# Reordering VectorE's bank evictions and ScalarE's squares and roundings in a recurrent layer with gated mixing

**Trace summary.** How to read it: one execution, slowest core, us unless ns; L and a number is a source line. 1 busy time by engine, 2 the same in 40 slices (tenths; PEclk the granted TensorE clock), 3 DMA queues, 4 the chain that set the end, 5 groups by cost and what they waited for, 6 DMA issues and landing times.

```text
span 1200.7 us, 21458 instructions
## 1 busy us (share of the span) xinstructions
PE 1176.4 (98%) x7016; PEld 1027.6 (86%) x7016; DVE 911.1 (76%) x1859; ACT 679.3 (57%) x1466; POOL 579.5 (48%) x629
## 2 busy tenths in 40 slices
PE   6899999999999999999999999999999999999998
PEld 5788888888888888888888888888888888888886
DVE  8867877778877778777778777788777787777874
ACT  7655555654566555556555565555565555655553
POOL 2644455535444545455454545454554445553534
PEclk9999999999999999999999999999999999999999
DMA  5111110111101111101111001111011111011000
GB/s 195 36 44 54 44 54 18 44 52 48 48 20 51 44 52 44 52 17 52 44 52 44 33 37 44 52 44 52 17 52 44 52 44 45 25 44 52 26 35 36
DMA packets 29796, 55.39 MB, mean 46 GB/s; under 512 B 2384, under 2 KB 3024, under 8 KB 29776
## 3 DMA queue, kind: packets, MB, share of 16 engines
q1 hardware_dynamic: 28800, 54.53, 12.5%
q10 hardware_dynamic: 976, 0.60, 0.2%
HBM read 38.35 MB, written 16.78 MB: 46 GB/s over the span
## 4 chain that ended last, share of the span: by engine, by line
PE 72%; DVE 19%; issue 7%; ACT 1%; DVEq 0%; POOL 0%; POOLq 0%; ACTq 0%
PE f_ps L1222 43%; DVE mix L916 8%; PE y_ps L1222 8%; PE s_ps L1460 6%; PE a_ps L1222 4%; DVE act L916 3%; DVE g L1043 3%; PE x_ps L1399 2%; PE f_ps L1256 2%; PE b_ps L1429 2%; DVE xkT_lo L832 2%; DVE ypick L1005 1%; PE a_ps L1394 1%; PE b_ps L1366 1%; PE a_ps L1366 1%
## 5 line engine op out<-in xcount | busy, mean ns | idle before, releaser
L1005 DVE TENSOR_TENSOR ypick<-x_ps,pick 128x256 f32<-128x256 f32 x192 | 80.8, 421 | 210.9 <-PE x_ps L1399 210.8
L419 POOL TENSOR_TENSOR v_lo<-v,v_hi 128x512 fp32r<-128x512 f32 x64 | 82.6, 1291 | 200.7 <-ACT v_hi L528 200.7
L434 POOL TENSOR_TENSOR actT_lo<-act,actT_hi 128x512 fp32r<-128x512 f32 x64 | 92.1, 1440 | 171.5 <-ACT actT_hi L661 170.4
L528 ACT ACTIVATE turn<-a_ps 128x256 f32<-128x256 f32 x192 | 73.1, 381 | 173.7 <-PE a_ps L1394 173.7
L1222 PE MATMUL f_ps<-xkT_hi,wfk_lo 128*128 128x256 f32 x512 | 151.6, 296 | 0.0
L1222 PE MATMUL f_ps<-xkT_lo,wfk_hi 128*128 128x256 f32 x512 | 144.6, 283 | 0.0
L1222 PE MATMUL f_ps<-xkT_hi,wfk_hi 128*128 128x256 f32 x512 | 144.5, 282 | 0.0
L916 DVE SCALAR_TENSOR_TENSOR mix<-xt,rest_mu,mix 128x256 f32<-128x256 f32 x128 | 142.3, 1152 | 0.8 <-ACT mix L528 0.8
L440 POOL TENSOR_TENSOR o<-o,g 128x512 f32<-128x512 f32 x62 | 85.5, 1379 | 98.2 <-DVE o L1056 98.2
L1222 PE MATMUL f_ps<-wr_hi,xrT_lo 128*128 128x512 f32 x256 | 112.6, 440 | 0.0
L1222 PE MATMUL f_ps<-wv_hi,xnT_lo 128*128 128x512 f32 x256 | 108.2, 423 | 4.0 <-DVE g L1043 1.1
(11 more groups left out here) (206 smaller groups left out, 3454.8 us busy)
## 6 DMA issues: line engine op xcount, KB each, us to landing
x_in<-x SPq DMA_DIRECT2D x32, 512.0 KB, 3.3
x_res<-x SPq DMA_DIRECT2D x32, 512.0 KB, 4.1
out<-o SPq DMA_DIRECT2D x64, 256.0 KB, 2.0
stage<-Wv_t SPq DMA_DIRECT2D x2, 512.0 KB, 7.4
g<-Wfk_t SPq DMA_DIRECT2D x2, 512.0 KB, 10.8
x_res<-Wfv_t SPq DMA_DIRECT2D x2, 512.0 KB, 13.8
gate_r<-Wr_t SPq DMA_DIRECT2D x1, 512.0 KB, 11.7
o<-Wr_t SPq DMA_DIRECT2D x1, 512.0 KB, 12.6
```

Source lines behind the costliest of these rows:

```text
L419: nc.gpsimd.tensor_tensor(v[t.par][1][:, j], v32, v[t.par][0][:, j].bitcast(F32), ALU.subtract).then_inc(v_lo, 1)
L434: nc.gpsimd.tensor_tensor(actT[1][:, half], act32[:, half], actT[0][:, half].bitcast(F32), ALU.subtract).then_inc(act_lo, 1)
L528: return nc.scalar.activation(out_, in_, ACT.Copy, **kw)
L1005: V.tensor_tensor(ypick, x_ps[:, 0:C].unsqueeze(1).to_broadcast([P, 2, C]), pick[:, i - 1], ALU.mult).then_inc(picked, 1)
```

**Timings so far.**

- time, median of 3 runs: 1200.53 us (1199.99 to 1201.1)
- the profiled execution: time / span: 1202.5 us / 1200.7 us
- TensorE busy (weight loads): 1176.4 us, 98% (1027.6 us, 86%)
- VectorE busy: 911.1 us, 76%
- ScalarE busy: 679.3 us, 57%
- GpSimd busy: 579.5 us, 48%
- TensorE's granted clock, mean: 0.998 of full speed
- one step in the steady part: 36.57 us (values of one tile began at 608.07, of the next at 644.64)
- chain that ended last: PE 72%, DVE 19%, issue 7%, ACT 1% of the span

**Task.**

```python
xn = _layernorm(x)
# recurrence, on h = layernorm(xn) * gamma + beta
keys, values, queries = h @ Wk.T + bk, h @ Wv.T + bv, h @ Wq.T + bq   # 64, 512, 64 wide
def step(W, qkv):
    q_t, k_t, v_t = qkv
    y_t = jnp.einsum('bds,bs->bd', W, q_t)
    err = jnp.einsum('bds,bs->bd', W, k_t) - v_t
    W = W - 0.01 * err[:, :, None] * k_t[:, None, :]
    return (W, y_t)
s = xn + y
# gated part; x_prev is xn of the token before
xr = mu_r * xn + (1.0 - mu_r) * x_prev
xk = mu_k * xn + (1.0 - mu_k) * x_prev
r = sigmoid(xr @ W_r.T)
out = r * (square(relu(xk @ W_k.T)) @ W_v.T)
g = silu(out)
x = x + s * g
```

**Modification.** In each step, on ScalarE, `squared(t, 1)` comes ahead of `key_part(n)` (before, it came behind `turned_blocks(t, 4)`); `turned_blocks(t, 4)` comes ahead of `s_high(p, 1)`; and `tanh_r(t, 0)` comes ahead of `xn_high(n)` and `key_high(n, 0)`. On VectorE, `s_low(p, 1)` moves from ahead of `y_added(p, 1)` to behind `pick_factors(t, 5)`, and `gated_mix(t, 1)` moves between `gate_mix(n, 0)` and `gate_mix(n, 1)`. No operation is added, removed or resized. TensorE, GpSimd, the prologue and the last tile keep their orders.

```diff
@@ ScalarE, step
                     relu(t, 1)
                     turned_blocks(t, 3)
+                    squared(t, 1)
                 if nxt:
                     key_part(n)
+                if main:
+                    turned_blocks(t, 4)
                 if prev:
                     s_high(p, 1)
+                if main:
+                    tanh_r(t, 0)
                 if nxt:
                     xn_high(n)
-                if main:
-                    turned_blocks(t, 4)
-                    squared(t, 1)
-                if nxt:
                     key_high(n, 0)
                 if main:
-                    tanh_r(t, 0)
                     turned_blocks(t, 5)
-                if main:
                     tanh_r(t, 1)
                 if nxt:
                     key_high(n, 1)
-                if nxt:
                     gate_part(n)
@@ VectorE, step
                 if main:
                     pick_factors(t, 4)
                 if prev:
-                    s_low(p, 1)
                     y_added(p, 1)
                 if nxt:
                     key_mix(n, 0)
                 if main:
                     pick_factors(t, 5)
+                if prev:
+                    s_low(p, 1)
                 if nxt:
                     key_mix(n, 1)
...
                 if nxt:
                     key_low(n, 1)
                     gate_mix(n, 0)
+                if main:
+                    gated_mix(t, 1)
+                if nxt:
                     gate_mix(n, 1)
-                if main:
-                    gated_mix(t, 1)
```

More of the change, by code:

```diff
@@ L1136, in step @@
                     gate_mix(n, 0)
-                    gate_mix(n, 1)
                 if main:
                     gated_mix(t, 1)
+                if nxt:
+                    gate_mix(n, 1)
             first = Tile(0, 0)
```

**Forecast.** TensorE was taken to bound the kernel, busy 98%. A 0.7 us key-mix loss, with the 0.32 us eviction gain taken back, gave net 0.3 to 0.65 us a step over 29 steps, taken as 13 us: 1213 us, range 1193 to 1222.

**Outcome.** Slower: a run takes 1.0% more time than it did.

The changed kernel takes 1212.67 us (median; 1211.62 to 1213.41) against 1200.32 us of the kernel before beside it: ratio 1.0101, 95% interval 1.0084 to 1.0119. It is slower by 1.0%, or about 12 us.

A forecast was written before the change was run, and what follows sets the result against it.

The forecast's parts named there:

- The main cause: held by two GpSimd operations in a row: VectorE's second key-mix half would be held by GpSimd's 2.38 us operation, then the 1.47 us one, ending near 639.9, not 638.99.
- The length of one key-mix operation where nothing holds it: On VectorE, one 128x256 key-mix operation was said to take 0.42 us elsewhere, against 2.42 us at GpSimd's pace.
- How late the half ends: VectorE's second key-mix half was to end near 639.9 where it had ended at 638.99.
- What that costs TensorE: The next pick and TensorE's coupling behind the key mix had 0.26 us of slack, so 0.7 us a step lost.
- The eviction ahead of the second gate-mix half: VectorE's second value-bank eviction comes one gate-mix half earlier, so TensorE's weight-load wait of 0.32 us a step should go.
- The key/query copy takes that gain back whole: ScalarE's copy loses its 0.6 us slack while TensorE wants it 0.3 us sooner; the 0.32 us regained is lost again.
- The eviction's earlier place in the whole change: The eviction's regained 0.32 us does not add to the 0.7 us key-mix loss, since the late key/query copy takes it back.
- The sum: Net loss of 0.3 to 0.65 us a step, over 29 steps 9 to 19 us, taken as 13.
- The way to the other side: VectorE's key mix starts 0.1 us before GpSimd's subtraction, held once; half ends 0.2 us sooner: 1194 us; chance of faster 0.29.

**Why the prediction was right, and in which terms it was off.**

The forecast was 1213 us; the measured time is 1212.67 us. Its steps, one by one:

*The main cause: held by two GpSimd operations in a row. Right.* The forecast said that the second half of the key mix would start just behind GpSimd's long subtraction, be held by it and then by the product behind it, and make the last pick late. In the trace of the changed kernel the half starts at 641.43, the subtraction at 641.27, and the half ends at 645.20, 0.28 us behind the end of the product. With only the product, and the sum behind it, held back until the half was done, the half took 2.72 us in place of 3.77 and the kernel 1197.8 us. With the state remainder (`s_low`, a 0.7 us subtraction of VectorE) moved into VectorE's idle gap ahead of the fifth pick, so that the half was ahead of both operations, it took 0.87 us and the kernel 1191.7 us. This double hold is the main cause of the measured slowdown: the stall that it makes costs TensorE 0.67 us a step. A smaller part is the eviction's new place: with it put back and all else kept, the kernel took 1207.7 us, so 5 of the 12 us went.

What the shared resource is can't be read from the trace, which shows only that one engine's operation ends behind the other's. The Trainium skill, page "SBUF — State Buffer", section "Who interferes with whom", states that a VectorE instruction with two inputs in SBUF contends with a GpSimd instruction that reads SBUF. The same page of the Trainium skill, section "SBUF: two separate sides", adds that the one that starts first has the shared ports for its whole length while the other blocks fully. The trace agrees on who waits: the operation that took 0.48 us alone took 2.33 us when it began 0.16 us behind the subtraction, and with the order of arrival turned round it was the subtraction that stretched, from 2.21 to 2.50 us. By the records the held operation ended only 0.28 us behind the subtraction, less than its own 0.48 us. The Trainium skill, page "SBUF — State Buffer", section "Who interferes with whom", also says that a VectorE instruction with at most one SBUF input, outside the modes that use two ports, does not contend. The trace agrees: the pick, which reads PSUM and one SBUF tile, took 0.41 us (645.13 to 645.54) while GpSimd's sum ran (645.00 to 646.34).

*The length of one key-mix operation where nothing holds it* was forecast as 0.42 us. That is a quarter of the 1.66 us of four overlapping gate-mix operations; one by itself takes 0.47 to 0.49 us. The sum didn't use this number.

*How late the half ends: 0.9 us forecast, 0.70 measured.* Against the fifth pick it ended 4.01 us on before and 4.71 us on after. The forecast took the 2.38 us of the subtraction before; without a VectorE operation let in at its start it took 2.21 us.

*What that costs TensorE: 0.7 us forecast, 0.58 and 0.09 measured.* The interval from the first kv matmul to the last coupling grew by 0.58 us, the next one by 0.09 us. The forecast counted 0.26 us of slack between the pick and the coupling; 0.21 us of it were used up (639.32 to 639.59 before, 645.54 to 645.59 after).

*The eviction ahead of the second gate-mix half: the wait it removes, 0.32 us forecast, 0.38 measured.*

*The key/query copy takes that gain back whole: wrong in size here.* The reason was right where the eviction was moved alone: the values began 0.38 us sooner, the copy and what follows it took 0.33 and 0.05 us of it back, and the kernel took 1201.2 us, no different. In the whole change only 0.16 us came back (0.11 + 0.05). This step failed: the forecast let the second gate-mix half come as much later in the whole change as by the eviction's move alone. But VectorE's work ahead of that half had become shorter. Its second key remainder, a subtraction of two SBUF tiles, took 0.68 us in place of 1.19, as GpSimd's sum (645.00 + 1.34 = 646.34) was over before it began at 647.41. VectorE then stood 0.10 us idle ahead of the eviction (648.01 + 0.87 = 648.88, the eviction at 648.98), which empties TensorE's kv product. The copy can't come sooner than this allows. It is not that TensorE was late by the stall: in the kernel with the state remainder moved forward the stall was gone, and the copy back stood 1.61 us behind the values as in the whole change (1.62), again with VectorE idle ahead of the eviction (0.22 us, ended by the kv product). In both kernels the eviction began 0.20 us behind TensorE's first keys-and-queries matmul; with the eviction moved alone it began 0.44 us behind. That the remainder is what the 0.23 us hang on was read from the timelines, not tried by itself.

*The eviction's earlier place in the whole change.* It had no wait to save there. With it put back and the rest kept, the values didn't wait either, as the eviction ended 1.49 us behind the first keys-and-queries matmul in place of 1.90, and the kernel took 1207.7 us, better than the 1212.7 of the whole change. The forecast counted the regained wait and its loss at the copy as one pair that cancels; in truth the move cost 0.18 us a step (36.92 against 36.74).

*Not foreseen: a gain of 0.11 us from the earlier squares.* Before, GpSimd ended the activations' remainder at 636.37 and TensorE's first kv matmul began at 636.51. With ScalarE squaring earlier (the squares are what the remainder is taken from) the remainder ended over 3 us ahead of that matmul. All four kernels with the new ScalarE order have 26.43 to 26.45 us ahead of it, the three with the old one 26.53 to 26.54. That the remainder is what it waited for was read from the timeline, not tried by itself.

*The sum.* 0.58 + 0.09 - 0.38 + 0.11 + 0.05 - 0.11 = 0.34 us a step, and so much the step itself grew (36.58 to 36.92); the forecast had 0.3 to 0.65. That 13 us came so near to the measured 12.35 was in part luck. The loss was priced about right (0.7 against 0.67), but two gains were missing from the terms: 0.22 us of the removed wait that stayed (0.38 less 0.16), and 0.11 us of the earlier squares. The middle of a wide range, 0.45 us a step, happened to cover them.

*The way to the other side* was named as the half winning the race with the subtraction by 0.1 us, to be held once and not twice, with 1194 us. In the changed kernel it lost by 0.16 us. With the state remainder moved forward it won and was held by neither, and the kernel took 1191.7 us.

**What to carry to other kernels.**

An operation of VectorE with two SBUF inputs costs what GpSimd is doing when it starts: here 0.48 us with a start 0.04 us ahead of GpSimd's subtraction, and 2.33 us with a start 0.16 us behind it. So before an operation is moved, on VectorE or on the engine that feeds GpSimd, write down which GpSimd operations start ahead of it and how long they and the next one last. The question is how many it queues behind, not how much work stands before it: in the kernel before, 0.6 us more work ahead of it cost nothing, as it met the same two. With ScalarE's new order, the same 0.7 us remainder behind the fifth pick and not ahead of it made 21 us (1191.7 to 1212.7), as the half then met two operations in place of none.

A wait that is removed is worth only what the next wait leaves. Ask which engine's result is due right behind it, and put both on the clock of the engine that waits. Then do it once more with the rest of the change in place: here, by the timelines, a 0.5 us shorter subtraction on VectorE took the wait away without the move.

**What the runs showed that I had not expected.**

With ScalarE's new order and the eviction's new place, but the state remainder ahead of the fifth pick, so that the half comes ahead of GpSimd's subtraction, the kernel is faster than before, 1191.7 against 1200.7 us (ratio 0.9919): the parts of this change are worth 9 us together as soon as one operation is moved out of the collision. And of two operations back to back on VectorE, each was held by a GpSimd operation of its own: VectorE got in between the two once, for one operation, and then waited for the next (3.77 us for 0.87 us of work). The GpSimd product that followed took 1.48 us, against 1.29 us where no VectorE operation came in at its start.
